# A quantized FFN kernel: another order of the small and large operations on VectorE and ScalarE in the steady loop

### Which function is being tuned?

```python
y = einsum('bct,bcd->bdt', x, weights[conditions])   # (128,32,256)
h = bitlinear(y, w1)       # w1: 1024 x 256
g = gelu(h)
out = x + bitlinear(g, w2) # w2: 256 x 1024

def bitlinear(x, w):
    # per row: scale = 127 / max(max|x|, 1e-5); x -> clip(round(x*scale), -128, 127) / scale
    # for w: scale = 1 / max(mean|w|, 1e-5);  w -> clip(round(w*scale), -1, 1) / scale
    return einsum('bsd,hd->bsh', xq, wq)
```

### What was edited?

On VectorE an even step did result(s-4), g maximum, y copy, y_max, g reciprocal, then step, h scale and inverse of the pair, and the odd step began with result(s-3). Now the y copy stands ahead of the g maximum, and result(s-3) ahead of the small operations of the pair; the odd steps of the loop are left with g maximum and reciprocal. On ScalarE a step that rounds a pair did g, y_mag, g_t; now it does g, g_t, y_mag. The computation is the same.

```diff
@@ vector
                 if not isinstance(s, int) or s >= 4:
                     result(s - 4, k)
+                copy_pair(pair - 1, 1 - n)
                 tile_max(s, k)
-                copy_pair(pair - 1, 1 - n)
                 pair_max(pair, n)
                 tile_rec(s, k)
+                if not isinstance(s, int) or s >= 3:
+                    result(s - 3, k + 1)
                 pair_step(pair, n)
                 pair_h_scale(1 - n)
                 pair_inv(pair, n)
+
+            def odd_step(i, k):
+                s = QUAD * i + k
+                tile_max(s, k)
+                tile_rec(s, k)
@@ vector, the loop
                     for n in range(2):
                         stage1_step(quad, 2 * n, 2 * quad + 2 + n, n)
-                        step(quad, 2 * n + 1)
+                        odd_step(quad, 2 * n + 1)
@@ scalar
                 gelu(s, k, 2 * i + k // 2)
+                copy_turned(s - 2, (k - 2) % RING)
                 if stage1_n is not None:
                     round_pair(2 * (i + 1) + stage1_n, stage1_n)
-                copy_turned(s - 2, (k - 2) % RING)
```

### Where does the old version spend its time?

How to read it: one execution, slowest core, us unless ns; L and a number is a source line. 1 busy time by engine, 2 the same in 40 slices (tenths; PEclk the granted TensorE clock), 3 DMA queues, 4 the chain that set the end, 5 groups by cost and what they waited for, 6 DMA issues and landing times.

```text
span 111.3 us, 2551 instructions
## 1 busy us (share of the span) xinstructions
PE 94.8 (85%) x696; PEld 63.9 (57%) x696; DVE 92.8 (83%) x213; ACT 84.4 (76%) x113; POOL 65.8 (59%) x119
## 2 busy tenths in 40 slices
PE   0874995596899999899989998999999895999780
PEld 0422862353676767666666757575757574676550
DVE  5369589999789898988989898989898989797881
ACT  4028389269789899889897979898889888899600
POOL 6568665184755565647474747474748474857800
PEclk9997599999999999999999999999999999999999
DMA  1997365754301722263136314530202020202025
GB/s 26 320 263 268 101 199 188 224 179 130 89 0 44 236 80 49 83 201 99 21 95 187 100 18 110 172 105 13 94 0 94 0 94 0 94 0 94 6 97 188
DMA packets 14427, 12.15 MB, mean 109 GB/s; under 512 B 4308, under 2 KB 13652, under 8 KB 14420
## 3 DMA queue, kind: packets, MB, share of 16 engines
q1 hardware_dynamic: 14020, 11.41, 33.8%
q0 software_dynamic: 400, 0.66, 2.1%
HBM read 7.34 MB, written 4.72 MB: 108 GB/s over the span
## 4 chain that ended last, share of the span: by engine, by line
PE 31%; DVE 25%; ACT 18%; issue 15%; DMA 5%; POOL 3%; SPq 1%; ACTq 0%; DVEq 0%; POOLq 0%
PE o_ps L429 9%; PE h_ps L391 9%; ACT g L737 7%; ACT g_t L744 6%; DVE y_max L537 6%; PE y_ps L380 6%; DVE g_max L561 5%; DMA w_in<-in_w 5%; DVE y_t L556 4%; DVE x_all L578 2%; POOL g_int L324 2%; PE gt_ps L413 2%; ACT y_mag L728 2%; PE yt_ps L358 1%; DVE y_step L542 1%
## 5 line engine op out<-in xcount | busy, mean ns | idle before, releaser
L561 DVE TENSOR_REDUCE g_max<-g 128x1 f32<-128x1024 f32 x32 | 38.8, 1213 | 4.5 <-ACT g L737 4.4
L737 ACT ACTIVATE g<-h_ps,h_scale 128x1024 f32<-128x1024 f32 x32 | 35.7, 1117 | 3.4 <-PE h_ps L391 3.3
L324 POOL TENSOR_SCALAR g_int<-g,g_inv 128x1024 int8<-128x1024 f32 x31 | 34.5, 1113 | 2.9
L391 PE MATMUL h_ps<-w_t,y_t 128*128 128x512 bf16 x128 | 32.7, 379 | 0.8 <-DVE y_t L556 0.8
L744 ACT ACTIVATE g_t<-gt_ps 128x1024 bf16<-128x1024 int8 x30 | 30.7, 1023 | 3.3 <-PE gt_ps L413 3.3
L429 PE MATMUL o_ps<-w_t,g_t 128*128 128x256 bf16 x224 | 29.1, 273 | 1.9 <-DVE x_all L578 1.7
L429 PEld LDWEIGHTS o_ps<-w_t,g_t 128*128 128x128 bf16 x224 | 21.1, 98 | 13.1 <-issue 4.5
L320 POOL TENSOR_SCALAR g_inv<-g_rec 128x1 f32<-128x1 f32 x32 | 7.9, 247 | 27.2 <-DVE g_rec L570 26.7
L380 PE MATMUL y_ps<-x_all,mix 128*128 (+1 forms) x64 | 18.3, 410 | 1.8 <-ACT mix L758 1.4
L578 DVE SCALAR_TENSOR_TENSOR x_all<-o_ps,o_scale,x_all 128x256 f32 (+1 forms) x28 | 13.5, 483 | 4.4 <-PE o_ps L429 1.5
L728 ACT ACTIVATE y_mag<-y_ps,y_inv 128x256 f32<-128x256 f32 x32 | 13.4, 470 | 5.0 <-DVE y_inv L547 5.0
(11 more groups left out here) (67 smaller groups left out, 65.0 us busy)
## 6 DMA issues: line engine op xcount, KB each, us to landing
out<-x_all SPq DMA_DIRECT2D x15, 256.0 KB, 2.2
x_all<-in_x SPq DMA_DIRECT2D x7, 512.0 KB, 3.9
w_in<-in_w SPq DMA_DIRECT2D x2, 512.0 KB, 4.5
w_in<-in_w SPq DMA_DIRECT2D x4, 256.0 KB, 3.2
x_all<-in_x SPq DMA_DIRECT2D x2, 256.0 KB, 4.9
mix_dram<-mix_samples SPq DMA_DIRECT2D x1, 512.0 KB, 3.4
mix<-mix_dram SPq DMA_DIRECT2D x24, 16.0 KB, 1.7
out<-x_all SPq DMA_DIRECT2D x2, 128.0 KB, 1.9
```

The source lines that it names most:

```text
L324: nc.gpsimd.tensor_scalar(g_int[:, k, :], g[:, k, :], g_inv[:, k:k + 1], 1.0, ALU.mult, ALU.mult).then_inc(g_int_ready, 1)
L391: ins = nc.tensor.matmul(h_ps[k % 2][:, n * HALF:(n + 1) * HALF], y_t[:, k // 2, (k % 2) * D + c * P:(k % 2) * D + (c + 1) * P], w1_t[:, c ...
L561: nc.vector.tensor_reduce(g_max[:, k:k + 1], g[:, k, :], AX.X, ALU.max, apply_absolute_value=True).then_inc(g_max_done, 1)
L737: nc.scalar.activation(g[:, k, :], h_ps[k % 2][:, :], ACT.Gelu_apprx_tanh, scale=h_scale[:, k:k + 1]).then_inc(g_ready, 1)
```

### What were the times without the change?

| | |
|---|---|
| time, median of 3 runs | 113.43 us (113.19 to 113.65) |
| profiled execution | 113.08 us, span 111.3 us |
| PE busy | 94.8 us (85%) |
| DVE busy | 92.8 us (83%) |
| ACT busy | 84.4 us (76%) |
| POOL busy | 65.8 us (59%) |
| PE L429 (second product), idle before | 1.9 us, of it 1.7 us for DVE x_all L578 |
| ACT L728 (y_mag), idle before | 5.0 us, all for DVE y_inv L547 |
| ACT L744 (g_t), idle before | 3.3 us, all for PE gt_ps L413 |
| ACT L737 (g), idle before | 3.4 us, of it 3.3 us for PE h_ps L391 |

### Did it help?

The edit cost 4.7% of the run time.

The changed kernel takes 118.53 us (median of 4 runs, 118.25 to 119.02) against 113.31 us for the kernel before beside it: ratio 1.0473, 95% interval 1.0443 to 1.0503, so 5.2 us slower. The span of the profiled execution went from 111.3 to 116.8 us.

The account below looks back on a forecast made before the run. The prediction took the main loop to be close to TensorE's own sequence, 5.29 us a pair without a stall against 5.41 on average. Saving 1.1 us over 12 pairs less 0.6 at the exit nets 0.5: 112.8 us, range 111.9 to 114.0.

Parts of the forecast that it names:

- The step that failed first: Main loop, VectorE: putting result ahead frees TensorE's output sum sooner, and ScalarE copies the turned g while y_inv is made.
- y_inv late behind result: Main loop handoffs: a possible way for each pair to lose another 0.1 us over the present 5.41 us.
- The second step that failed: Main loop: ScalarE's 0.28 us wait for y_inv is part of the 0.12 us a pair lost to waits.
- the new ring of 5.32 us a pair: Main loop, y transposes through g_t, g, g_t and y_mag: 5.32 us against 5.41, saving 0.09 us in each of 12 pairs.
- from the turning of y to the first g_t: First term of the main loop's ring, from the y transposes to g_t: 1.57 us.
- The two g_t to g and the second g_t to y_mag: Ring terms on ScalarE: g_t to g 0.92 us, the second g_t about 0.92 us start to start.
- g, put at 1.11 less 0.09 of overlap: Ring term on ScalarE: g takes 1.11 us; neighbours on ScalarE overlap by about 0.09 us, taken off the ring's sum.
- y_mag with its handoff: Last ring terms: y_mag 0.84 us on ScalarE and a handoff of about 0.05 us.
- The exit: Loop's exit: with g_t first, y_mag starts at 72.66 instead of 72.02, 0.6 us later, and all of it shows.
- The ring has no slack: Strongest way to slower: 12 pairs losing 0.1 us each cost 1.2 us, exit 0.6, ending at 115.2 us; slower by over 0.5%: 0.21.

### Why was the prediction wrong?

**The main cause.** The prediction was 112.8 us, half a microsecond faster than before; the kernel took 118.53, 5.2 us slower. About 3.5 us of that are a collision of two engines that the prediction did not have in it. With result ahead of the pair's small operations, y_step or h_scale (the step and the scale of h, 128x2 elements each) comes to its turn just behind the start of GpSimd's g_int and is held until g_int is through: up to 0.92 us instead of 0.16 for y_step, up to 1.03 instead of 0.22 for h_scale, in six pairs. y_inv, y_mag and then TensorE's turning of y follow, so that such a pair takes 6.1 to 6.3 us. With the same two operations made by tensor_reduce, in the same order and on the same bytes of y_max (the guard and the factors left out, so the values differ), the kernel took 115.07 us, and they ran in 0.14 us while g_int ran. With y_step and h_scale put back ahead of result it took 115.13 us. This is shown from two sides, by the form and by the place. The traces add up to the same: the six pairs with a held operation took 36.94 us together in the changed kernel, and the same six took 33.50 us with ScalarE's new order alone, where nothing is held.

**The step that failed first: with result ahead of the small operations, y_inv is still made in time, while ScalarE copies the turned g.** TensorE did get its output sum free sooner: its waits for result, 1.7 us before, are gone. But y_inv came too late. The durations of the small operations were taken from the trace before, where in the loop they always ran ahead of g_int, and what they would meet in their new place was not looked at. The trace before had what was needed:

```profile
71.61 0.17 DVE L542 TENSOR_SCALAR y_step<-y_max 128x2 f32<-128x2 f32 x1
...
72.53 1.11 POOL L324 TENSOR_SCALAR g_int<-g,g_inv 128x1024 int8<-128x1024 f32 x1
...
73.43 0.39 PE L358 MATMUL yt_ps<-ident,y_mag 128*128 128x128 f16 x4
```

y_step stands 0.92 us ahead of g_int. The change put a result of 0.48 us and its wait for o_ps, 0.71 us in a held pair, into that gap. "y_inv late behind result" was named among the ways to a slower kernel, at 0.1 us a pair; a held pair lost about 0.6.

**The second step that failed: ScalarE's wait for y_inv costs time, and the new ring of 5.32 us a pair saves 0.09 us.** In the trace before y_mag starts at 72.02 us and TensorE turns its result at 73.43, 1.41 us later. Where TensorE stands waiting for y_mag, as at the exit, that distance is 0.89 us. So y_mag had 0.5 us to spare, and the 0.28 us that ScalarE stood before it cost nothing. The change spent this reserve: in the changed kernel's pairs without a held operation y_mag starts 4.48 us behind the turning before it, where it was 3.88 in the pair above.

The ring that this closes was named rightly: turning of y, y, turning of g, g_t, g, g_t, y_mag, and again. But with ScalarE's new order alone the kernel took 115.05 us, at 5.51 us a pair over ten pairs against 5.41 before, so ten pairs lost 1.0 us where a gain of 0.9 was forecast. The pairs took about 5.44 and 5.60 us in turn. The term that was mis-sized most is the first, from the turning of y to the first g_t: it was put at 1.57 us and measured 1.60 and 1.83. The two g_t to g and the second g_t to y_mag, put at 0.92, took 0.92 to 0.94; g, put at 1.11 less 0.09 of overlap, took 1.04 and 1.02 to the next start; y_mag with its handoff, put at 0.89, took 0.96 and 0.89. In the pairs of 5.60 us TensorE's product y_ps begins 0.44 us behind the turning instead of 0.23; why, stays open.

**The exit.** It was put at 0.6 us more, since the last turning of y stands at the head of TensorE's queue. The last pair took 5.37 us with ScalarE's order alone and 5.38 in the changed kernel, against 4.76 before: 0.6 us. That step held. What the prediction did not have is that VectorE's order alone costs the same there, 5.37 us, as y_inv and so y_mag come later behind result.

**The slower side.** "The ring has no slack" was named as the strongest way to a slower kernel, at 0.1 us a pair and 115.2 us. That is what ScalarE's order alone gives, 115.05 us at 5.51 us a pair. It lay outside the stated range, which ended at 114.0, so the range would have missed for the ring alone; the collision came on top. By the turnings of y in the two traces: over the ten pairs from 36.56 to 94.64 us the changed kernel takes 58.08 us where before took 54.11, so 4.0 us more; the exit 0.6; and 0.9 us were lost before those pairs, in a stretch that holds the first collision (y_step at 34.65 us took 0.70 us). Together they make 5.5 us, as the spans do.

**Why the parts don't add up.** VectorE's order alone cost 0.8 us (113.98) and had no collision: result did not have to wait, and y_step ran 0.60 us ahead of g_int. ScalarE's order alone cost 1.9 us and had none either, as the small operations stood ahead of result. Only together is TensorE late with the output sum while VectorE has put the small operations behind it. Where both orders are there and nothing is held (115.07 and 115.13 us), the time is that of ScalarE's order alone: both spend the same reserve of y_mag and pay the same 0.6 us at the exit.

That copy, cast and tensor_scalar can take the shared pair of ports, with source and destination in SBUF, and that tensor_reduce can't, is what the Trainium skill states ("SBUF — State Buffer", Who interferes with whom; the conditions are in "VectorE: DVE Perf Modes", Mode 2×_2P). The runs agree for tensor_scalar, which was held until g_int ended, and for tensor_reduce, which was not; that the ports are the reason and no other shared part, the traces can't show.

### What carries over to other kernels?

When small VectorE operations are moved, look at what GpSimd does at their new time, not only at their length: a tensor_scalar on 128x2 elements in SBUF cost 0.92 us here because a 1.12 us GpSimd operation had started 0.2 us before it. If it can't be placed ahead of that, another form can help: tensor_reduce and reciprocal ran beside g_int at 0.14 and 0.15 us. Before a wait is counted as gain, look at how long the result then lies until its reader takes it: here y_mag had 0.5 us to spare, so ScalarE's wait for y_inv cost nothing, and moving y_mag 0.6 us later closed a ring over two engines. And the sum of such a ring, taken from rows in which it was still open, can come out too low: here it gave 5.32 us a pair, and the closed ring ran at 5.44 and 5.60.

### What did the hardware show that was not expected?

- Which VectorE instructions started while GpSimd's tensor_scalar from SBUF to SBUF ran: reciprocal 128x2 (0.15 us), tensor_reduce 128x2 (0.14 us) and 128x1024 (1.20 us). tensor_scalar 128x2 f32 that came 0.11 to 0.44 us behind the recorded start of g_int did not: it ended 0.02 us behind g_int.
- The order of starting decides, but for a small margin: h_scale that started 0.04 us ahead of g_int took its usual 0.22 us, and g_int its usual 1.12; y_step at 0.07 us behind the recorded start of g_int was not held either.
- It goes the other way too, and the trace before shows it once at the start-up: GpSimd's g_inv, 0.22 us elsewhere, took 1.03 us (22.32 to 23.35) beside VectorE's tensor_scalar w_mag on 128x2048 (22.04 to 23.25).
- A beat of two pairs: 5.45 us without and 6.1 to 6.3 us with a collision, in turn. A pair that was held leaves the next one with the small operations at 0.10 us or less ahead of g_int or at its start. A weaker beat is there without any collision: 5.29 and 5.54 us in the kernel before, 5.44 and 5.60 with ScalarE's order alone.
